# Attention scores in two 64-row tiles of 256 columns, issued in pairs of head groups

## The chip, the cores and the metric

The kernel runs on one core of one Trainium2 chip. The metric is the device time of one execution in microseconds (us); three executions of the kernel before gave 481.2, 481.64 and 482.29, median 481.64. The engines have short names in the profile: PE is TensorE's matmul, PEld its weight load, DVE is VectorE, ACT is ScalarE, POOL is GpSimd and SP is SyncE, which issues DMAs.

## The reference, cut to what matters

Two transformer-like layers work on `x` of shape (8, 128, 512). Layer 0 is an autocorrelation attention and a sparse feed-forward, layer 1 is a cross attention with 16 heads and a feed-forward by heads. The change touches the scores of layer 1's cross attention, for each of 8 batches, with 128 queries and 128 context rows:

```python
C_q = Q @ Wq_d
C_kv = K @ Wkv_d
CqWqk = (C_q @ W_qk).reshape(b, n, H, LKV)          # H = 16, LKV = 32
scores = jnp.einsum('bnhl,bkl->bhnk', CqWqk, C_kv) / jnp.sqrt(LKV)
attn = jax.nn.softmax(scores, axis=-1)
...
out = jnp.einsum('bhnk,bkhd->bnhd', attn, V_up)
```

So a head's scores contract over 32 values only, and every head uses the same `C_kv`.

## The kernel before, in words

The program is written by hand, engine by engine, with semaphores; the order on each engine is the order of its `step` function. Ten steps t = 0 to 9 form a software pipeline over the 8 batches. In step t, part **a** is layer 0's attention of batch t, part **b** is layer 0's feed-forward of batch t-1, part **c** is layer 1's cross attention of batch t-2, and part **d** (step 9 only) the first units of layer 1's feed-forward by heads. Steps 2 to 7 are a loop (`Fori`, two steps in its body) with a, b and c together; step 8 has b and c; step 9 has c and d. After step 9 the rest of the feed-forward by heads runs.

Part b splits its 1792 hidden columns into chunks q = 0 to 3 (512, 512, 512, 256). For a chunk, `hidden(q)` (L850) makes 12 matmuls, `masked_hidden(q)` (DVE, L1208) gates them, `hidden_T(q)` (PE, L769 by the helper `turn`) transposes, ACT copies the high half (`hT_hi`, L555), DVE computes the low half (`hT_lo`, `hidden_low`, L1278), and `ffn_out(q)` (L870) makes three passes of four matmuls: hT_hi by w2_hi, hT_hi by w2_lo, hT_lo by w2_hi. Its third pass waits for `hT_lo`. `gate_2(q)` (L840) is one matmul between these.

Part c keeps `ckv` as a block diagonal: head r of a group of four has its 32 rows and its 128 columns, and the rest is zero. So one matmul of 128 rows by 512 columns gives the scores of a group of four heads (`scores(k)`, L907, k = 0 to 3). Group k goes to PSUM bank 2 + k % 2; after that DVE takes the maximum of each head (`softmax_shift(k)`, L1230), ACT the exponentials (`probs(k)`, L590), PE the transposes (`probs_T(k)`, L769) into the same bank, and ACT copies these to SBUF (`probs_T(k)`, L597, which counts c_pT). `scores(2)` and `scores(3)` need the banks back, so they wait for the copies of groups 0 and 1. `attended` (L920) multiplies by the values: 16 matmuls of 128 rows by 32 columns of the array, four column groups in turn.

On PE the stretch of a loop step around the change is: hidden(1), scores(0), gate_2(2), scores(1), ffn_out(0), hidden(2), probs_T(0), weights_T of part a, probs_T(1), hidden_T(1), gate_2(3), scores(2), scores(3), ffn_out(1), probs_T(2), hidden_T(2), probs_T(3), weight_coefficients (L812), attended (L920), hidden(3). On DVE the same stretch is: top_nine of part a (L1121 to L1141), hidden_low(0), masked_hidden(1), softmax_shift(0) and (1), top_weights of part a, mask(2), softmax_shift(2) and (3), hidden_low(1), masked_hidden(2). In step 9 PE has scores(0), head_down(1), head_up(3), scores(1), head_up(4), probs_T(0), probs_T(1), scores(2), head_down(2), scores(3) (head_up is L945, head_down L953). SP reloads `qT`'s buffer with the next batch's context when all four groups have counted c_s.

Matmuls here are float32, which the profile records as two weight loads and two matmuls for each matmul of the program; the feed-forward's are float32r, one of each. In the profile's rows `128*128` is the tile of the array, the second pair the moving operand.

Of the kernel before, what the change touches and what calls it, by code (L numbers as in the profile page):

```python
# [1 line left out]

# [9 lines left out]
ALU = mybir.AluOpType  # L28
ACT = mybir.ActivationFunctionType
AX = mybir.AxisListType.X  # L30

P = 128
# [8 lines left out]
LQ, LKV, NH, HD = 64, 32, 16, 32  # L41
# [77 lines left out]
def build(nc, x, ctx_v, ctx_t, gates, c1r, c2r_in, w1_in, w2_in, wq_in, wqk_in, wkv_in, wv_in, up_in, down_in,  # L119
          perm, fwd_in, inv_in, ident_in, desc_in, out, scratch):  # L120
    es = ExitStack()
    with es:
        def sb(name, shape, dt=F32):
            return es.enter_context(nc.sbuf_tensor(name, shape, dt))
# [3 lines left out]
        def sig(name, per=1, base=0):  # L128
            return Signal(es.enter_context(nc.semaphore(name)), per, base, s_const)
# [56 lines left out]
        ckv = sb("ckv", [P, RG, P])  # L186
        qT = sb("qT", [P, CT, P])
# [3 lines left out]
        nsmax = sb("nsmax", [P, HG, RG])  # L191
        probs_all = sb("probs_all", [P, 2 + HG, D])
        pr = probs_all[:, 0:2, :].rearrange("p n (r t) -> p n r t", r=RG)
        prT = probs_all[:, 2:2 + HG, :]
        sums = sb("sums", [P, HG, RG])
# [7 lines left out]
        bank = [es.enter_context(nc.psum_tensor(f"bank{i}", [P, 512], F32)) for i in range(8)]  # L203
# [80 lines left out]
        c_s = sig("c_s", HG, 1)  # L284
# [3 lines left out]
        c_pT = sig("c_pT", HG)  # L288
# [218 lines left out]
        def _(act):  # L507
# [75 lines left out]
            def probs(k, s):  # L583
                act.wait_ge(*c_max.upto(s, k + 1))
                if k >= 2:
                    act.wait_ge(*c_pTp.upto(s, k - 1))
                else:
                    act.wait_ge(*c_x3Tp.upto(s - 1))
                for r in range(RG):
                    e = act.activation(pr[:, k % 2, r, :], bank[2 + k % 2][:, r * P:(r + 1) * P], ACT.Exp,  # L590
                                       bias=nsmax[:, k, r:r + 1], accum_out=sums[:, k, r:r + 1])
                e.then_inc(c_exp.sem, 1)

            def probs_T(k, s):
# [43 lines left out]
            def step(t, par, a, b, c):  # L638
# [56 lines left out]
                if c:  # L695
                    probs(0, sc)
                    probs(1, sc)
# [11 lines left out]
                if c:  # L709
                    probs(2, sc)  # L710
                    probs(3, sc)
# [53 lines left out]
        def _(pe):  # L765
# [68 lines left out]
            def gate_2(q, s):  # L834
                k0, n = CHUNKS[q]
                if first(s):
                    pe.wait_ge(s_lo.sem, len(c2_pieces))
                pe.wait_ge(*b_r.upto(s))
                pe.wait_ge(*b_eq.upto(s, q))
                pe.matmul(bank[5][:, 0:n], r_s[:], c2_s[:, k0:k0 + n], start=True, stop=True).then_inc(b_int.sem, 1)  # L840
# [56 lines left out]
                    m = pe.matmul(bank[3][:, k * P:(k + 1) * P], wqk[:, k * P:(k + 1) * P], cq[:], start=True, stop=True)  # L897
                m.then_inc(c_qTp.sem, 1)

            def scores(k, s):  # L900

                pe.wait_ge(*c_qT.upto(s))
                if k == 0:
                    pe.wait_ge(*c_v.upto(s))
                if k >= 2:
                    pe.wait_ge(*c_pT.upto(s, k - 1))
                pe.matmul(bank[2 + k % 2][:], qT[:, k, :], ckv[:].rearrange("p r t -> p (r t)"), start=True, stop=True)\  # L907
                    .then_inc(c_s.sem, 1)

            def probs_T(k, s):  # L910
                pe.wait_ge(*c_exp.upto(s, k + 1))
# [2 lines left out]
            def attended(s):  # L914

                pe.wait_ge(*c_pT.upto(s))
                for k in range(HG):
                    for r in range(RG):
                        h = RG * k + r
                        m = pe.matmul(bank[2][HD * r:HD * (r + 1), k * P:(k + 1) * P], va[:, HD * h:HD * (h + 1)],  # L920
                                      prT[:, k, r * P:(r + 1) * P], start=True, stop=True)
                m.then_inc(c_pv.sem, 1)

            def attended_T(s):
# [11 lines left out]
            def head_up(v):  # L936
                u, g, at = UNITS[v]
                pe.wait_ge(*m_wl.upto(g))
                pe.wait_ge(*m_xl.upto(v))
                for pair in range(2):  # L940
                    pe.wait_ge(*m_act.upto(v - 2, pair + 1))
                    for r in range(2):
                        passes = ((up_hi, gn_hi), (up_lo, gn_hi), (up_hi, gn_lo))
                        for j, (w, x) in enumerate(passes):
                            m = pe.matmul(up_bank(v, pair)[:, r * UT:(r + 1) * UT], w[:, g, 2 * pair + r, :], x[:, v, :],  # L945
                                          start=j == 0, stop=j == len(passes) - 1)
                    m.then_inc(m_up.sem, 1)
# [9 lines left out]
            def step(t, par, a, b, c):  # L957
                sa, sb_, sc = t, t - 1, t - 2
# [36 lines left out]
                if c:  # L995
                    scores(0, sc)
                if b:
                    gate_2(2, sb_)
                if d:
                    head_down(1)  # L1000
                    head_up(3)
                if c:
                    scores(1, sc)
                if d:
                    head_up(4)
                if b:
# [8 lines left out]
                if b:  # L1015
                    hidden_T(1, sb_)
                    gate_2(3, sb_)
                if c:
                    scores(2, sc)
                if d:  # L1020
                    head_down(2)
                if c:
                    scores(3, sc)
                if b:
                    ffn_out(1, sb_)
                if c:
# [7 lines left out]
                if c:  # L1034
                    attended(sc)
# [49 lines left out]
        def _(dve):  # L1085
# [141 lines left out]
            def softmax_shift(k, s):  # L1227

                dve.wait_ge(*c_s.upto(s, k + 1))
                dve.tensor_reduce(nsmax[:, k, :], bank[2 + k % 2][:].rearrange("p (r t) -> p r t", t=P), AX, ALU.max,  # L1230
                                  negate=True).then_inc(c_max.sem, 1)

            def divided(s):
# [231 lines left out]
```

## Time and profile before

| | |
|---|---|
| Runs (median; lowest to highest) | 481.64 us; 481.2 to 482.29 |
| Span of the profiled execution, all that the profile times | 481.6 us |
| PE, PEld busy | 412.6 us (86%), 297.3 us (62%) |
| DVE, ACT, POOL busy | 338.0 us (70%), 226.1 us (47%), 81.2 us (17%) |
| Mean granted clock of TensorE | 0.944 of full |
| Scores (L907), union of their time | 32.8 us in 64 records |

The profiled execution lies 0.04 us from the median of the runs. Busy time is a share of the whole span; which engine sets the end is read from the chain that ended last and, within a stretch, from which wait ends last.

### The profile page before, as it was taken

Reading aid. Unit: us, or ns where it says so; the run is one execution under the profiler, and the core shown is the slowest. Engines: PE = TensorE matmul, PEld = TensorE weight load, DVE = VectorE, ACT = ScalarE, POOL = GpSimd, SP = SyncE. Lnnn points to the kernel's source line nnn. Section 1 sums busy time; section 2 is a strip of 40 time slices with the busy share of each in tenths; the row PEclk is TensorE's granted clock in tenths of the full one; section 3 lists DMA queues with packets and bytes.
Section 4 is the critical chain, followed back from the end, with each engine's and each line's share of the span. In section 5 each row is a group of like instructions: output and inputs, shape, how many; then the busy total and the mean of one; then the engine's idle time right before and its main releaser. Section 6 shows DMA issues by size and latency. Waiting matters only on the chain.

```text
span 481.6 us, 7463 instructions
## 1 busy us (share of the span) xinstructions
PE 412.6 (86%) x2424; PEld 297.3 (62%) x2424; DVE 338.0 (70%) x840; ACT 226.1 (47%) x618; POOL 81.2 (17%) x102
## 2 busy tenths in 40 slices
PE   4156969899999996999999959999999899696985
PEld 1123746577667764776667648766776677573763
DVE  2753997689779875797789747986897684722531
ACT  5422423446273715453546153444553435487753
POOL 1755069100010011000200110002000400100153
PEclk9758988999999998899999997999999999898998
DMA  8441145001010101001102010021000551100242
GB/s 299 134 140 61 60 131 169 2 0 49 19 46 1 65 2 46 0 7 59 44 0 63 3 46 0 0 65 44 0 5 22 169 219 44 45 1 0 79 152 78
DMA packets 19103, 28.53 MB, mean 59 GB/s; under 512 B 1664, under 2 KB 10880, under 8 KB 19072
## 3 DMA queue, kind: packets, MB, share of 16 engines
q1 hardware_dynamic: 8496, 16.98, 11.1%
q0 software_dynamic: 1552, 6.42, 3.8%
q10 hardware_dynamic: 9024, 4.79, 3.2%
q8 instruction: 11, 0.18, 0.1%
q14 instruction: 20, 0.16, 0.1%
HBM read 22.02 MB, written 6.29 MB: 59 GB/s over the span
## 4 chain that ended last, share of the span: by engine, by line
PE 73%; DVE 11%; ACT 7%; issue 6%; POOL 1%; DMA 1%; DVEq 0%; ACTq 0%; POOLq 0%
PE bank L870 16%; PE bank L850 13%; PE bank L769 10%; PE bank L907 6%; PE bank L817 5%; PE bank L945 5%; PE bank L812 3%; PE bank L799 3%; PE bank L785 2%; PE bank L897 2%; PE bank L920 2%; DVE work L1149 2%; PE bank L953 1%; PE bank L886 1%; ACT work L521 1%
## 5 line engine op out<-in xcount | busy, mean ns | idle before, releaser
L443 POOL TENSOR_TENSOR vare<-mv,eps 128x1 f32<-128x1 f32 x32 | 6.4, 201 | 348.0 <-DVE mv L1101 348.0
L590 ACT ACTIVATE probs_all<-bank,nsmax 128x128 f32<-128x128 f32 x128 | 45.1, 377 | 36.9 <-DVE nsmax L1230 36.9
L555 ACT ACTIVATE hT_hi<-bank 128x512 fp32r<-128x512 f32 (+1 forms) x32 | 17.3, 542 | 89.2 <-PE bank L769 89.2
L870 PE MATMUL bank<-w_hi,hT_hi 128*128 128x512 f32 x112 | 41.4, 487 | 1.4 <-ACT hT_hi L555 1.1
L457 POOL TENSOR_TENSOR w_lo<-probs_all,w_hi 128x1024 fp32r<-128x1024 f32 x14 | 33.7, 2407 | 23.4 <-ACT w_hi L636 22.7
L850 PE MATMUL bank<-w_hi,x1T_hi 128*128 128x512 f32 (+1 forms) x128 | 35.5, 401 | 0.3 <-DVE x1T_lo L1271 0.3
L907 PE MATMUL bank<-ckv,qT 128*128 128x512 f32 x64 | 32.8, 612 | 0.0
L870 PE MATMUL bank<-w_hi,hT_lo 128*128 128x512 f32 x112 | 31.3, 396 | 1.4 <-DVE hT_lo L1278 1.4
L769 PE MATMUL bank<-ident,probs_all 128*128 128x128 f32 x192 | 29.1, 275 | 3.6 <-ACT probs_all L590 3.6
L850 PE MATMUL bank<-w_lo,x1T_hi 128*128 128x512 f32 (+1 forms) x128 | 32.2, 374 | 0.0
L1230 DVE TENSOR_REDUCE nsmax<-bank 128x4 f32<-128x512 f32 x32 | 21.5, 686 | 15.0 <-PE bank L907 14.1
L870 PE MATMUL bank<-w_lo,hT_hi 128*128 128x512 f32 x112 | 31.7, 400 | 0.0
L850 PE MATMUL bank<-w_hi,x1T_lo 128*128 128x512 f32 (+1 forms) x128 | 31.1, 365 | 0.0
L870 PEld LDWEIGHTS bank<-w_hi,hT_hi 128*128 128x128 f32 x112 | 20.8, 193 | 15.9 <-issue 11.7
L840 PE MATMUL bank<-c_s,r_s 128*128 128x512 f32 (+1 forms) x32 | 16.8, 524 | 14.5 <-DVE r_s L1179 13.5
L817 PE MATMUL bank<-work,inv 128*128 128x512 f32 x64 | 29.0, 595 | 0.0
L769 PEld LDWEIGHTS bank<-ident,probs_all 128*128 128x128 f32 x192 | 22.8, 141 | 8.7 <-ACT probs_all L590 5.1
L590 ACT ACTIVATION_READ_ACCUMULATOR probs_all<-bank,nsmax 128x1 f32 x128 | 27.6, 216 | 0.0
L1162 DVE TENSOR_TENSOR work<-bank,work 128x512 f32<-128x512 f32 x32 | 20.0, 685 | 10.7 <-PE bank L812 10.7
L850 PEld LDWEIGHTS bank<-w_hi,x1T_hi 128*128 128x128 f32 x128 | 22.1, 197 | 7.1 <-issue 3.6
L769 PE MATMUL bank<-ident,ffn 128*128 128x128 f32 x144 | 23.3, 281 | 3.8 <-DVE ffn L1105 3.5
L850 PEld LDWEIGHTS bank<-w_lo,x1T_hi 128*128 128x128 f32 x128 | 23.4, 196 | 4.5
(142 smaller groups left out, 964.1 us busy)
## 6 DMA issues: line engine op xcount, KB each, us to landing
probs_all<-in_w SPq DMA_DIRECT2D x14, 512.0 KB, 3.7
scratch<-probs_all ACTq DMA_DIRECT2D x16, 256.0 KB, 2.3
ctx_in<-in_ctx SPq DMA_DIRECT2D x8, 256.0 KB, 3.2
x_and_x<-in_x SPq DMA_DIRECT2D x8, 256.0 KB, 3.4
qT<-in_ctx_t SPq DMA_DIRECT2D x8, 256.0 KB, 2.6
probs_all<-in_c2r SPq DMA_DIRECT2D x2, 448.0 KB, 7.0
inv<-in_inv SPq DMA_DIRECT2D x1, 384.0 KB, 5.4
fwd<-in_fwd ACTq DMA_DIRECT2D x1, 256.0 KB, 3.9
```

Source lines behind the costliest of these rows:

```text
L457: i = pool.tensor_tensor(lo, raw, hi.bitcast(F32), ALU.subtract)
L555: act.activation(hT_hi[:, 0:n], bank[4][:, 0:n], ACT.Copy).then_inc(b_hT.sem, 1)
L590: e = act.activation(pr[:, k % 2, r, :], bank[2 + k % 2][:, r * P:(r + 1) * P], ACT.Exp, bias=nsmax[:, k, r:r + 1], accum_out=sums[:, k, r ...
L769: m = pe.transpose(dst[:, k * P:(k + 1) * P], src[:, k * P:(k + 1) * P], ident[:])
L817: m = pe.matmul(bank[1][:], inv[:, 2 + j, :], xo[:, j, :], start=j == 0, stop=j == 3)
L840: pe.matmul(bank[5][:, 0:n], r_s[:], c2_s[:, k0:k0 + n], start=True, stop=True).then_inc(b_int.sem, 1)
L850: m = pe.matmul(bank[6][:, 0:n], x[:, k, :], w[:, k, k0:k0 + n], start=j == 0, stop=j == len(passes) - 1)
L870: m = pe.matmul(bank[7][:], x[:, k * P:(k + 1) * P], w[:, k0 // P + k, :], start=q == 0 and j == 0, stop=q == nq - 1 and j == len(passes) - 1)
L907: pe.matmul(bank[2 + k % 2][:], qT[:, k, :], ckv[:].rearrange("p r t -> p (r t)"), start=True, stop=True)\
L945: m = pe.matmul(up_bank(v, pair)[:, r * UT:(r + 1) * UT], w[:, g, 2 * pair + r, :], x[:, v, :], start=j == 0, stop=j == len(passes) - 1)
L1162: m = dve.tensor_tensor(xo[:, 2 * j + k, :], bank[1 - j][:], kf[:, 2 * j + k, :], ALU.mult)
L1230: dve.tensor_reduce(nsmax[:, k, :], bank[2 + k % 2][:].rearrange("p (r t) -> p r t", t=P), AX, ALU.max, negate=True).then_inc(c_max.sem, 1)
```

## The change

Each group k was one matmul of the whole array. Now two groups are issued together as a pair: for each of two weight blocks c, two matmuls use one half b of the array's rows each (64 rows: two heads' 32 rows), with the 256 columns of these two heads, and write to bank 2 + b. So bank 2 + b holds, after the pair, heads 2b and 2b + 1 of both groups. DVE, ACT and `attended` index accordingly. The second pair waits for both copies (c_pT of 2) before its first matmul. In PE's order the scores of group 1 move ahead of gate_2(2), and those of group 2 move behind head_down(2) (step 9 only).

```diff
 # ACT, probs(k, s)
                 for r in range(RG):
+                    group, head = k // 2 * 2 + r // 2, k % 2 * 2 + r % 2
                     e = act.activation(pr[:, k % 2, r, :], bank[2 + k % 2][:, r * P:(r + 1) * P], ACT.Exp,
-                                       bias=nsmax[:, k, r:r + 1], accum_out=sums[:, k, r:r + 1])
+                                       bias=nsmax[:, group, head:head + 1], accum_out=sums[:, group, head:head + 1])
 # PE
-            def scores(k, s):
+            def scores(pair, s):
                 pe.wait_ge(*c_qT.upto(s))
-                if k == 0:
+                if pair == 0:
                     pe.wait_ge(*c_v.upto(s))
-                if k >= 2:
-                    pe.wait_ge(*c_pT.upto(s, k - 1))
-                pe.matmul(bank[2 + k % 2][:], qT[:, k, :], ckv[:].rearrange("p r t -> p (r t)"), start=True, stop=True)\
-                    .then_inc(c_s.sem, 1)
+                else:
+                    pe.wait_ge(*c_pT.upto(s, 2))
+                for c in range(2):
+                    for b in range(2):
+                        rows = slice(2 * LKV * b, 2 * LKV * (b + 1))
+                        m = pe.matmul(bank[2 + b][:, 2 * P * c:2 * P * (c + 1)], qT[rows, 2 * pair + c, :],
+                                      ckv[rows, 2 * b:2 * b + 2, :].rearrange("p r t -> p (r t)"), start=True, stop=True)
+                        if c == 1:
+                            m.then_inc(c_s.sem, 1)
 # PE, attended(s)
+                        j, at = k // 2 * 2 + r // 2, (k % 2 * 2 + r % 2) * P
                         m = pe.matmul(bank[2][HD * r:HD * (r + 1), k * P:(k + 1) * P], va[:, HD * h:HD * (h + 1)],
-                                      prT[:, k, r * P:(r + 1) * P], start=True, stop=True)
+                                      prT[:, j, at:at + P], start=True, stop=True)
 # PE, step
                     gate_2(2, sb_)
                 if d:
                     head_down(1)
                     head_up(3)
-                if c:
-                    scores(1, sc)
                 if d:
                     head_up(4)
...
                     gate_2(3, sb_)
-                if c:
-                    scores(2, sc)
                 if d:
                     head_down(2)
                 if c:
-                    scores(3, sc)
+                    scores(1, sc)
 # DVE, softmax_shift(k, s)
-                dve.tensor_reduce(nsmax[:, k, :], bank[2 + k % 2][:].rearrange("p (r t) -> p r t", t=P), AX, ALU.max,
+                p, b = k // 2 * 2, k % 2
+                dve.tensor_reduce(nsmax[:, p:p + 2, 2 * b:2 * b + 2],
+                                  bank[2 + b][:].rearrange("p (c r t) -> p c r t", c=2, t=P), AX, ALU.max,
                                   negate=True).then_inc(c_max.sem, 1)
```

## Rows read from the trace of the kernel before

**Rows 1.** The page's chain that ended last: shares by engine and by line.
```profile
PE 73%; DVE 11%; ACT 7%; issue 6%; POOL 1%; DMA 1%; DVEq 0%; ACTq 0%; POOLq 0%
PE bank L870 16%; PE bank L850 13%; PE bank L769 10%; PE bank L907 6%; PE bank L817 5%; PE bank L945 5%; PE bank L812 3%; PE bank L799 3%; PE bank L785 2%; PE bank L897 2%; PE bank L920 2%; DVE work L1149 2%; PE bank L953 1%; PE bank L886 1%; ACT work L521 1%
```

**Rows 2.** The chain in order of time, step 2: start us, us, what, count.
```profile
106.27 0.86 PE bank L907 x2
...
115.59 1.72 PE bank L907 x4
```

**Rows 3.** The same chain, step 2, around the column-tiled matmuls of L920.
```profile
121.38 1.72 PE bank L812 x4
123.09 1.01 PE bank L920 x32
124.10 1.61 PE bank L850 x12
```

**Rows 4.** Timeline: records running at 123.10; then PE behind L920. Start us, us.
```profile
123.02 0.32 PE L920 MATMUL bank<-probs_all,va 128*32 128x128 f32 x4
...
124.61 0.63 PE L850 MATMUL bank<-w_lo,x1T_hi 128*128 128x256 f32 x4
125.08 0.63 PE L850 MATMUL bank<-w_hi,x1T_lo 128*128 128x256 f32 x4
```

**Rows 5.** Timeline, low half and third pass of ffn_out(0), steps 2 and 7.
```profile
108.94 0.68 DVE L1278 TENSOR_TENSOR hT_lo<-bank,hT_hi 128x512 fp32r<-128x512 f32 x1
109.67 0.41 PEld L870 LDWEIGHTS bank<-w_hi,hT_lo 128*128 128x128 f32 x2
109.90 0.39 PE L870 MATMUL bank<-w_hi,hT_lo 128*128 128x512 f32 x1
...
351.18 0.68 DVE L1278 TENSOR_TENSOR hT_lo<-bank,hT_hi 128x512 fp32r<-128x512 f32 x1
...
352.16 0.62 PE L870 MATMUL bank<-w_hi,hT_lo 128*128 128x512 f32 x2
```

**Rows 6.** Timeline, the same place in step 1, where PE was idle before it.
```profile
61.34 0.68 DVE L1278 TENSOR_TENSOR hT_lo<-bank,hT_hi 128x512 fp32r<-128x512 f32 x1
...
62.07 0.73 PE L870 MATMUL bank<-w_hi,hT_lo 128*128 128x512 f32 x2 [1.42 <-DVE hT_lo L1278]
```

**Rows 7.** Timeline around the second pair's place, step 2.
```profile
115.07 0.60 ACT L597 ACTIVATE probs_all<-bank 128x512 f32<-128x512 f32 x1 [0.19 <-PE bank L769]
...
115.43 1.88 PE L907 MATMUL bank<-ckv,qT 128*128 128x512 f32 x4
...
116.53 1.51 DVE L1230 TENSOR_REDUCE nsmax<-bank 128x4 f32<-128x512 f32 x2
...
117.96 0.68 DVE L1278 TENSOR_TENSOR hT_lo<-bank,hT_hi 128x512 fp32r<-128x512 f32 x1
...
118.98 0.39 PE L870 MATMUL bank<-w_hi,hT_lo 128*128 128x512 f32 x1
```

**Rows 8.** Timeline around the second pair's place, step 8.
```profile
398.72 1.09 ACT L597 ACTIVATE probs_all<-bank 128x512 f32<-128x512 f32 x2 [3.41 <-PE bank L769]
...
403.09 1.08 PE L870 MATMUL bank<-w_hi,hT_lo 128*128 128x512 f32 x4
```

**Rows 9.** Step 9: a stretch's busy times (PEclk: granted clock), timeline, chain.
```profile
438.00:439.60 1.60, 1.60 (x2) 0.13 (x1) 0.00 (x0) 0.57 (x1) 0.00 (x0) 0.50 0.00 0
...
437.73 1.98 PE L907 MATMUL bank<-ckv,qT 128*128 128x512 f32 x2
...
439.63 1.08 PE L953 MATMUL bank<-ffn,c 128*32 128x256 f32 x8
440.47 0.37 ACT L590 ACTIVATE probs_all<-bank,nsmax 128x128 f32<-128x128 f32 x1 [1.90 <-DVE nsmax L1230]
440.65 1.19 PE L907 MATMUL bank<-ckv,qT 128*128 128x512 f32 x2
...
442.87 1.25 ACT probs_all L590 x7
```

## The prediction

> **What bounds the kernel now.** I read the chain that ended last first, by engine and line: PE holds 73% of it, and the scores, L907, 6%, some 28 us [rows 1]. So the scores look like PE time that sets the end, and a change that halves it looks like a gain. The same chain in order of time shows the price of one: two records, 0.86 us for a matmul of 512 columns, 3.44 us for the four of a step, in one unbroken run of PE [rows 2]. That view puts time on PE wherever PE was not idle, and so hides waits that end just as PE arrives. The timeline shows these. In ffn_out(0), behind the first two score matmuls, the third pass needs `hT_lo` from DVE. DVE ends it at 109.62, and the weight load that waits for it starts at 109.67; in step 7, the last of the six loop steps, DVE ends at 351.86 and the matmul follows 0.30 us later as in step 2 [rows 5]. DVE reaches that subtraction through its own queue (top_nine of part a), which no score matmul feeds. So at this place PE and DVE arrive together, and a PE that comes sooner waits for DVE. In ffn_out(1), behind the other two score matmuls, it is nearly so again: `hT_lo` ends at 118.64, its matmul runs at 118.98 [rows 7].
>
> I measure the changes against the profiled execution, whose span of 481.6 us is the median of the runs to 0.04 us; nothing has to be carried over.
>
> **The pair by itself.** A record of 512 columns takes 0.43 us on the path [rows 2], so one of 256 columns takes 0.215, and a pair is eight of these. If the two halves of the array's rows work at the same time, that is four after each other, 0.86 us against 1.72. That float32 tiles overlap is seen at L920, with tiles of 32 columns: four records run at once at 123.10 [rows 4], and 32 records take 1.01 us [rows 3], where eight rounds of 128 columns (a quarter of 0.43) are 0.86. I take it that row tiles do the same; no row shows one, so the other end of that bound is no overlap, 1.72.
>
> Going to tiles and back costs something at L920. The way in is 1.01 - 0.86 = 0.15. The way out stands in L850 behind it, 1.61 for 12 records [rows 3] where later ones of this shape go at 0.47 for four [rows 4]: 1.61 - 1.41 = 0.20. The new weight loads have 128 columns where those have 32, so I take 0.2 each way and put 0.1 more into the range. A pair is then 0.86 + 0.4 = 1.26, and saves 0.45. Were PE the bound, sixteen pairs would give 7 us. The Trainium skill (TensorEngine Tiling (Array Packing), Key Properties) says that a change of tiling mode drains the engine; rows 3 agree, with 0.35 us for both ways. Its section Theoretical Speedup gives up to 2x for a contraction of 64 or less; by that alone a pair would take 0.86, which changes only the pairs that PE bounds (step 8, below), and the forecast would be 0.4 us lower.
>
> **First pair, steps 2 to 7.** PE gets 0.45 us ahead and then stands before the third pass of ffn_out(0). How soon that starts when PE is idle shows in step 1: DVE ends at 62.02, the two matmuls take 0.73 from 62.07 [rows 6] against 0.62 when the weights were there before [rows 5]; so the stream starts 0.05 + 0.11 = 0.17 after DVE. Now it is 0.28 to 0.30 [rows 5]. PE gains 0.12 of its 0.45, and the rest is idle.
>
> **Second pair, steps 2 to 7.** It must wait for both copies. The second one ends at 115.67, and PE's first score matmul is at 115.43 now [rows 7]. Behind the waiting instruction stands all of ffn_out(1); nothing of it needs the bank, but PE runs in order. With the same 0.17 the pair streams from 115.84, or 115.72 with the 0.12 from before (PE's transposes and the copies move along). It ends at 116.58. A reduce starts some 0.2 after its last stream: four records at 0.43 from 115.43 end at 117.15, and the second reduce ends at 118.04 after 0.69 [rows 7], so it began at 117.35. Both maxima can therefore start at 116.78. DVE's first one starts now at 116.53, so it is 0.25 later; but the second, which now stands until 117.35, follows directly at 117.39, an operation being 0.61 behind the one before (117.35 to 117.96). `hidden_low` then starts at 118.00 against 117.96, ends at 118.68, and the matmul streams at 118.85 against 118.98. PE itself, with 0.2 for the way out and eight records at 0.23, is there at 118.6. So the step gains 0.13, and this already holds the 0.12 of the first pair: if that failed, it would be 0. ACT's exponentials of the second pair start 0.25 later; their transposes stand behind ffn_out(1) and cover it. Bounds for a loop step: a gain of 0.2 (waits a little shorter) to a loss of 0.1 (the second tile's weight load not hidden). Six steps: **-0.8**, from -1.2 to +0.6.
>
> **Step 8** has no part a, so DVE is early for ffn_out(0), and PE keeps the 0.45. The copies end at 399.81 [rows 8], now 0.45 sooner, 399.36. Stream from 399.53 to 400.39, first maximum at 400.59, `hidden_low` 1.22 later at 401.81, its end at 402.49, matmul at 402.66 against 403.09 [rows 8]: **-0.4**, from -0.6 to -0.2.
>
> **Step 9** is a chain of waits, and here the new order costs. Now scores(2) starts at 437.73, before head_down(2), and ACT's exponentials of group 2 start at 440.47, while scores(3) is still to come [rows 9]. After the change head_down(2) goes first, 1.02 us (439.63 to 440.65), to 438.75. The granted clock is 0.50 there, the 1.2 GHz level [rows 9], so the pair is 4 x 0.43 + 0.2 and ends at 440.7. The maxima start at 440.9, exponentials at 441.6; two groups of them take some 2.9 us (twice 1.25 for seven of eight, and the first ones [rows 9]), to 444.5. Now they end at 444.12. **+0.4**; at full clock the pair would end 0.86 sooner, so the range is -0.4 to +0.6. The first pair there replaces one group's 0.86 by about as much and stands between column-tiled matmuls; nothing.
>
> **Costed at nothing.** SP's reload of `qT` waits for the fourth count of c_s, and the next loads of context and `x` stand behind it in SP's queue; the count comes about 0.5 us sooner, and their readers are in the next step. POOL is not passed. The new addressing in DVE and ACT keeps the element counts; `attended` keeps its instructions. Eight more weight loads and matmuls a step load beside the streams, if the tiles overlap.
>
> Sum: -0.8 - 0.4 + 0.4 = -0.8, of which I keep -0.6, since most of the open costs are losses: **481.0 us**, the change's own range 479.6 to 482.4.
>
> **The rivals.** (1) The row tiles don't overlap: the change does not do what it says. A pair is 1.72 + 0.4 = 2.1, 0.4 more than now, and from an excess of zero on it decides, since DVE gives slack only to a PE that is early. The second pair adds the wait, 0.25 + 0.17 behind the present start, and the 0.4 less what of the switch lies in that wait: about 0.6. A loop step loses 1.0, six of them 6, step 8 as much, step 9 about 2 (the first pair now delays the gelu before its exponentials, the second takes 3.4 us at half clock): 491. Against it: L920's four at once [rows 4]. (2) The gain reaches the end, since DVE gets earlier by something that I do not see: 7 us less the wait of the second pair, 6 x 0.25: 476. Against it: DVE's end and the weight load 0.05 us apart [rows 5]. (3) The second pair bounds DVE: were its streams only partly beside each other, by 0.3 us or more, the maxima would start at 117.1, `hidden_low` 0.3 later than now, and each loop step would lose 0.15 to 0.3: 481.6 + 1.5 + 0.4 - 0.2 = 483.3.
>
> **How the numbers follow.** Forecast 0.77, no overlap 0.12, gain to the end 0.05, partly overlapped 0.06. What a measurement of this kernel can tell from no change is 0.2%, 0.96 us: faster is below 480.7, slower above 482.6. Of the forecast's 0.77, 0.27 lies below 480.7 (no loss in step 9, or 0.2 in each loop step), 0.05 above 482.6. Faster 0.27 + 0.05 = 0.32; slower 0.05 + 0.12 + 0.06 = 0.23; same 0.45. The range 479.6 to 483.3 leaves out rivals 1 and 2 and a little.
>
> **What would show it.** A pair of eight records on the path for about 0.9 us in the timeline of the scores, with two at once: right; eight records 0.21 apart: rival 1. PE idle some 0.3 us before the third pass of ffn_out(0), with DVE's `hT_lo` as what ended it, in steps 2 to 7, and DVE's times there unchanged: the main step right; that idle missing and DVE earlier: rival 2. PE idle before the second pair until the second copy's end. In step 9 the first exponential of group 2 at about 1.1 us later within its step, the last at about 0.4. It is wrong if the maxima wait for the second pair by more than 0.3 us, or if the loop's length changes by more than 0.2 us a step with the tiles at work side by side.

## The result and the profile after

The changed kernel takes 486.05 us (median of four runs, 484.32 to 486.63) beside 481.97 for the kernel before on the same chip: a ratio of 1.0083, 95% interval 1.0061 to 1.0106. It is slower by about 4 us, outside the predicted range. Ratios leave out executions of over 1.5% above the fastest of their kernel (two of the last experiment's twelve). Line numbers have moved: scores are L895 now, `ffn_out` L855, `gate_2` L825, `turn` L754, `attended` L911, `hT_lo` L1267, `softmax_shift` L1218, the exponentials L575, the copies L582, `head_up` L936, `head_down` L944.

The profiled execution has a span of 484.8 us and a mean granted clock of 0.931, before 481.6 and 0.944. The chain that ended last, by engine and by line, answers to [rows 1]:

```profile
PE 67%; DVE 13%; ACT 9%; issue 7%; POOL 1%; DMA 1%; DVEq 0%; ACTq 0%; POOLq 0%
PE bank L855 16%; PE bank L835 11%; PE bank L754 9%; PE bank L802 5%; PE bank L936 5%; PE bank L797 3%; PE bank L784 3%; PE bank L895 3%; PE bank L770 2%; DVE work L1136 2%; PE bank L911 2%; PE bank L882 2%; PE bank L944 1%; PE bank L871 1%; DVE work L1113 1%
```

The scores fell from 6% to 3%, as meant, and DVE and ACT took over what PE gave up (11 to 13%, 7 to 9%). So the tiles work; the time went elsewhere. The timeline of step 2 answers to [rows 5, 7], that of step 8 to [rows 8]. The first row shows the records that run at 107.10; in brackets stand the idle time before a group and what ended it:

```profile
106.94 0.49 PE L895 MATMUL bank<-ckv,qT 64*128 64x256 f32 x2
...
106.94 1.13 PE L895 MATMUL bank<-ckv,qT 64*128 64x256 f32 x8
...
109.66 0.68 DVE L1267 TENSOR_TENSOR hT_lo<-bank,hT_hi 128x512 fp32r<-128x512 f32 x1
...
110.40 0.76 PEld L855 LDWEIGHTS bank<-w_hi,hT_lo 128*128 128x128 f32 x4 [0.47 <-DVE hT_lo L1267]
110.40 1.20 PE L855 MATMUL bank<-w_hi,hT_lo 128*128 128x512 f32 x4
...
115.69 0.60 ACT L582 ACTIVATE probs_all<-bank 128x512 f32<-128x512 f32 x1 [0.19 <-PE bank L754]
...
116.44 1.13 PE L895 MATMUL bank<-ckv,qT 64*128 64x256 f32 x8 [0.22 <-ACT probs_all L582]
...
117.57 1.29 DVE L1218 TENSOR_REDUCE nsmax<-bank 128x4 f32<-128x512 f32 x2 [0.23 <-PE bank L895]
...
118.78 0.68 DVE L1267 TENSOR_TENSOR hT_lo<-bank,hT_hi 128x512 fp32r<-128x512 f32 x1
...
119.51 1.19 PE L855 MATMUL bank<-w_hi,hT_lo 128*128 128x512 f32 x4
...
399.37 1.29 DVE L1218 TENSOR_REDUCE nsmax<-bank 128x4 f32<-128x512 f32 x2 [4.23 <-PE bank L895]
...
400.58 0.68 DVE L1267 TENSOR_TENSOR hT_lo<-bank,hT_hi 128x512 fp32r<-128x512 f32 x1
...
401.32 1.20 PE L855 MATMUL bank<-w_hi,hT_lo 128*128 128x512 f32 x4
```

Two records run at once, and eight take about 1.1 us. Behind the first pair PE's weight load stands idle 0.47 us for `hT_lo`, which DVE ends at 110.34; behind the second, DVE's maxima wait for PE. Both are what the prediction described. In the waits of the whole run the weight loads of the third passes, of all chunks together, now wait 14 times for DVE, 6.9 us in all; before it was once, 1.9 us.

The steps of the pipeline, cut at the first record of `attended` and of step 9's queries (L897 before, L882 after), show where the time went. The half-clock column is the time with a granted clock of 0.50, the 1.2 GHz level:

| Stretch | Before, us | at half clock | After, us | at half clock |
|---|---|---|---|---|
| start to `attended` of step 2 | 123.02 | 27.3 | 123.67 | 30.7 |
| `attended`, step 2 to step 7 | 242.27 | 13.7 | 240.33 | 10.2 |
| `attended`, step 7 to step 8 | 40.88 | 0 | 40.52 | 0 |
| to the queries of step 9 | 19.48 | 6.8 | 18.70 | 3.4 |
| to `attended` of step 9 | 19.86 | 3.4 | 21.32 | 10.0 |
| to the end | 36.06 | 3.2 | 40.25 | 12.9 |

Up to step 9's queries the changed kernel is 2.4 us ahead, part of it since the clock stood at half for 3.4 us less (44.3 against 47.8). Then it loses 1.46 us in step 9 and 4.2 us after it, where it issues the same instructions as before. The windows show the clock there (columns: stretch, its length, the busy time of PE, PEld, DVE, ACT and POOL, then the granted clock):

```profile
423.21:434.54 11.33, 8.71 (x75) 6.94 (x73) 2.53 (x5) 10.56 (x31) 0.00 (x0) 1.00 0.01 1
434.54:444.53 9.99, 6.36 (x28) 3.53 (x28) 2.27 (x5) 5.36 (x22) 0.00 (x0) 0.50 0.00 0
444.53:451.61 7.08, 6.36 (x56) 4.97 (x56) 2.72 (x5) 3.58 (x6) 0.55 (x2) 0.50 0.01 2
```

The clock is at half for 17.07 us on end, from 434.54 to 451.61. Before, it was at half from 437.40 to 440.81, 3.4 us, around the scores of [rows 9]. The timeline of step 9 shows what PE did ahead of the fall and in the stretch:

```profile
433.48 0.66 PE L754 MATMUL bank<-ident,probs_all 128*128 128x128 f32 x4 [2.07 <-ACT probs_all L575]
434.88 1.11 PE L754 MATMUL bank<-ident,probs_all 128*128 128x128 f32 x4 [0.74 <-ACT probs_all L575]
435.92 1.08 PE L944 MATMUL bank<-ffn,c 128*32 128x256 f32 x8
436.94 2.08 PE L895 MATMUL bank<-ckv,qT 64*128 64x256 f32 x8
...
439.05 1.29 DVE L1218 TENSOR_REDUCE nsmax<-bank 128x4 f32<-128x512 f32 x2 [9.65 <-PE bank L895]
439.77 0.37 ACT L575 ACTIVATE probs_all<-bank,nsmax 128x128 f32<-128x128 f32 x1 [3.15 <-DVE nsmax L1218]
...
441.33 1.11 PE L754 MATMUL bank<-ident,probs_all 128*128 128x128 f32 x4 [2.32 <-ACT probs_all L575]
442.73 1.11 PE L754 MATMUL bank<-ident,probs_all 128*128 128x128 f32 x4 [0.29 <-ACT probs_all L575]
444.53 1.93 PE L911 MATMUL bank<-probs_all,va 128*32 128x128 f32 x32 [0.69 <-ACT probs_all L582]
447.18 1.12 PE L754 MATMUL bank<-ident,x2n 128*128 128x128 f32 x4 [0.72 <-ACT x2n L586]
```

In the kernel before, the stretch at half clock and PE's waits were:

```profile
437.40:440.81 3.41, 3.41 (x15) 1.00 (x12) 0.69 (x1) 1.05 (x4) 0.00 (x0) 0.50 0.00 0
...
432.01 1.02 PE L907 MATMUL bank<-ckv,qT 128*128 128x512 f32 x2
...
435.68 0.66 PE L769 MATMUL bank<-ident,probs_all 128*128 128x128 f32 x4 [1.22 <-ACT probs_all L590]
437.08 0.86 PE L769 MATMUL bank<-ident,probs_all 128*128 128x128 f32 x4 [0.74 <-ACT probs_all L590]
...
442.03 0.66 PE L769 MATMUL bank<-ident,probs_all 128*128 128x128 f32 x4 [0.19 <-ACT probs_all L590]
444.16 0.66 PE L769 MATMUL bank<-ident,probs_all 128*128 128x128 f32 x4 [1.48 <-ACT probs_all L590]
```

The pair takes 2.08 us here against 1.13 in the loop, four transposes 1.11 against 0.66, the 32 records of `attended` 1.93. PE's four waits for the exponentials add up to 5.4 us; before they were 3.6.

### The profile page after: what moved, and what is told of

Same layout as the page of the kernel before. It is cut to its first block, busy times and chain, and to the rows that moved or that the text cites. A ratio compares the mean times of both kernels' runs of the same rounds, so it can differ in the third digit from the quotient of the medians.

```text
span 484.8 us, 7583 instructions
## 1 busy us (share of the span) xinstructions
PE 412.3 (85%) x2488; PEld 300.2 (62%) x2488; DVE 337.5 (70%) x840; ACT 225.4 (46%) x618; POOL 81.2 (17%) x102
## 4 chain that ended last, share of the span: by engine, by line
PE 67%; DVE 13%; ACT 9%; issue 7%; POOL 1%; DMA 1%; DVEq 0%; ACTq 0%; POOLq 0%
PE bank L855 16%; PE bank L835 11%; PE bank L754 9%; PE bank L802 5%; PE bank L936 5%; PE bank L797 3%; PE bank L784 3%; PE bank L895 3%; PE bank L770 2%; DVE work L1136 2%; PE bank L911 2%; PE bank L882 2%; PE bank L944 1%; PE bank L871 1%; DVE work L1113 1%
## 5 line engine op out<-in xcount | busy, mean ns | idle before, releaser
L575 ACT ACTIVATE probs_all<-bank,nsmax 128x128 f32<-128x128 f32 x128 | 45.1, 378 | 40.9 <-DVE nsmax L1218 40.9
L855 PE MATMUL bank<-w_hi,hT_hi 128*128 128x512 f32 x112 | 36.7, 444 | 1.4 <-ACT hT_hi L539 1.1
L754 PE MATMUL bank<-ident,probs_all 128*128 128x128 f32 x192 | 30.3, 283 | 5.4 <-ACT probs_all L575 5.4
L855 PE MATMUL bank<-w_hi,hT_lo 128*128 128x512 f32 x112 | 32.7, 408 | 1.7 <-DVE hT_lo L1267 1.4
L855 PE MATMUL bank<-w_lo,hT_hi 128*128 128x512 f32 x112 | 31.8, 401 | 0.0
L1218 DVE TENSOR_REDUCE nsmax<-bank 128x4 f32<-128x512 f32 x32 | 20.6, 685 | 15.5 <-PE bank L895 15.5
L754 PEld LDWEIGHTS bank<-ident,probs_all 128*128 128x128 f32 x192 | 23.7, 146 | 10.9 <-ACT probs_all L575 7.0
L575 ACT ACTIVATION_READ_ACCUMULATOR probs_all<-bank,nsmax 128x1 f32 x128 | 27.7, 217 | 0.0
L855 PEld LDWEIGHTS bank<-w_hi,hT_hi 128*128 128x128 f32 x112 | 20.2, 193 | 11.9 <-issue 7.3
L825 PE MATMUL bank<-c_s,r_s 128*128 128x512 f32 (+1 forms) x32 | 14.7, 460 | 14.3 <-DVE r_s L1166 13.2
L855 PEld LDWEIGHTS bank<-w_hi,hT_lo 128*128 128x128 f32 x112 | 20.2, 190 | 10.7 <-DVE hT_lo L1267 6.9
L754 PE MATMUL bank<-ident,ffn 128*128 128x128 f32 x144 | 23.2, 281 | 3.8 <-DVE ffn L1092 3.6
```

Of the source, the lines that this page charges most:

```text
L754: m = pe.transpose(dst[:, k * P:(k + 1) * P], src[:, k * P:(k + 1) * P], ident[:])
L855: m = pe.matmul(bank[7][:], x[:, k * P:(k + 1) * P], w[:, k0 // P + k, :], start=q == 0 and j == 0, stop=q == nq - 1 and j == len(passes) - 1)
L1218: dve.tensor_reduce(nsmax[:, p:p + 2, 2 * b:2 * b + 2], bank[2 + b][:].rearrange("p (c r t) -> p c r t", c=2, t=P), AX, ALU.max, negate=Tr ...
```

## The experiments

Each kernel was timed beside the kernel before on its own chip, over five rounds; a "tail" below is the stretch from step 9's queries to the end, which is 55.92 us with 6.6 at half clock before and 61.57 with 22.9 after. Tails and times at half clock are read from one profiled execution of each kernel, ratios from all runs.

**Tiles in steps 2 to 8 alone.** Step 9 keeps whole matmuls and the order of before; DVE, ACT and `attended` choose their indices alike.

```diff
-                if c:
+                if c and not d:
                     scores(0, sc)
+                if d:
+                    whole_scores(0, sc)
...
+                    whole_scores(1, sc)
                     head_up(4)
...
                 if d:
+                    whole_scores(2, sc)
                     head_down(2)
+                    whole_scores(3, sc)
-                if c:
+                if c and not d:
                     scores(1, sc)
```

> The changed kernel with step 9 alone put back (whole 128-row matmuls of 512 columns and the old order there); steps 2 to 8 keep the paired tiles. Theory (the loss is made in step 9: the exponentials start later, PE idles more between them, the granted clock stays at half and the work behind it runs at half clock): the loss goes away, ratio to the kernel before 0.996 to 1.000, half clock in step 9 for about 3.4 us as before, attended to the end of the program as long as before. Rival (the tiles themselves cost, by switching in each step): the loss stays, ratio 1.006 or more.

Measured: 481.18 us (12 runs), ratio 0.9974 [0.9948, 1.0001]. The loss is gone without the pairs of step 9, and what is left, an interval that just reaches no change, is about the small gain forecast for steps 2 to 8. The profiled execution happens to be the longest of the twelve (485.15, clock 0.938; the shortest is 478.46 at 0.950): even in the old order step 9's tail can have 12.2 us at half clock.

**Tiles in step 9 alone**, with the new order there; steps 2 to 8 as before.

```diff
-                if c:
+                if d:
                     scores(0, sc)
+                if c and not d:
+                    whole_scores(0, sc)
...
+                if c and not d:
+                    whole_scores(2, sc)
+                    whole_scores(3, sc)
                 if d:
                     head_down(2)
-                if c:
                     scores(1, sc)
```

> The kernel before with the paired tiles and the new order in step 9 alone. Theory (step 9 makes the loss): ratio 1.006 to 1.012, half clock for 10 us or more from about the second softmax half of step 9. Rival (the tiles cost in each step): ratio within 0.002 of 1.

Measured: 485.69 us, ratio 1.0074 [1.0044, 1.0103]; tail 58.62 us with 15.7 at half clock. Step 9 by itself holds the loss.

**The order and the waits alone**, with whole 128-row matmuls everywhere.

```diff
-                    pe.wait_ge(*c_pT.upto(s, k - 1))
+                    pe.wait_ge(*c_pT.upto(s, 2))
...
                     scores(0, sc)
+                    scores(1, sc)
...
+                if d:
+                    head_down(2)
                 if c:
                     scores(2, sc)
-                if d:
-                    head_down(2)
-                if c:
                     scores(3, sc)
```

> The new order and the new wait (two groups together, the second pair behind both copies, in step 9 behind head_down(2)) with the whole 128-row matmuls of before, no tiles. Theory: each loop step loses about 0.4 us, since the second maximum starts at about 117.8 in place of 117.35 and hidden_low behind it; step 9 loses as in the changed kernel or more; ratio 1.010 to 1.018. So the tiles give back what the order costs in the loop. Rival (the tiles cost): ratio below the changed kernel's 1.008.

Measured: 488.03 us, ratio 1.0121 [1.0096, 1.0146]. A loop step, from part a's first matmul to `attended`, takes 22.01 us against 21.555 before: six times 0.45 is 2.7 us, the price of the common wait without the tiles. Tail 60.00 us with 11.8 at half clock. The order, then, loses in step 9 without any tile.

**The second pair ahead of head_down(2)**, so that scores don't stand behind it.

```diff
                 if c:
                     scores(1, sc)
+                if d:
+                    head_down(2)
...
-                if d:
-                    head_down(2)
```

> The changed kernel with the second pair ahead of head_down(2) in step 9, all else as changed. Theory by order alone: the exponentials of group 2 start about 1 us sooner than in the changed kernel, and the chain up to attended is 0.5 to 1.5 us shorter; if the clock then comes back after one window as before, ratio 0.998 to 1.002; if it stays at half, 1.004 to 1.008, and then the pairing itself (both waits and both maxima together, PE idle behind them) is what holds the clock down, not head_down's place.

Measured: 485.21 us, ratio 1.0074 [1.0045, 1.0103]; half clock from 434.86 to 451.93, as long as in the changed kernel. The exponentials of group 2 start 4.39 us after those of group 1 end, in place of 5.03, and from the queries to `attended` it is 20.45 us in place of 21.32; the ratio lies among those of the changed kernel, 1.0083 here and 1.0055 in a later run. The place of head_down(2), on which the prediction put its step 9 term, is a small part of the cost at most.

**TensorE kept busy in step 9.** The changed kernel with 27 useless matmuls into a free bank, 8 and 4 of them ahead of and between the first pair's transposes, 11 and 4 at the second's. Nothing reads what they write.

```diff
+            def keep_busy(n):
+                pe.wait_ge(*m_act.upto(3))
+                for _ in range(n):
+                    pe.matmul(bank[4][:, 0:UT], up_hi[:, 0, 0, :], gn_hi[:, 0, :], start=True, stop=True)
...
                     head_up(4)
+                    keep_busy(8)
                 if c:
                     probs_T(0, sc)
+                if d:
+                    keep_busy(4)
```

> The changed kernel with 27 matmuls of no use (128x256, to a bank that nothing reads) put into PE's waits of step 9: 8 behind head_up(4), 4 behind probs_T(0), 11 behind the second pair, 4 behind probs_T(2). They add work and move none. Theory (the loss is the granted clock, which stays at half because PE stands idle between the exponentials): the half-clock stretch shrinks from 17 us to under 7 us, the work from the second pair to attended and behind it goes at full speed, and the time falls to a ratio of 0.996 to 1.002 in spite of the added work. Rival (the loss is the later exponentials, a chain of ACT, DVE and PE, and the clock only accompanies it): the ratio stays at 1.006 to 1.010 or rises.

Measured: 478.45 us (11 runs), ratio 0.9916 [0.9891, 0.9942]: more work on PE, about 8 us less than the changed kernel, and faster than either expectation. Its step 9, in the timeline of PE (L930 are the useless ones):

```profile
429.07 1.12 PE L930 MATMUL bank<-w_hi 128*128 128x256 f32 x8
431.31 0.66 PE L754 MATMUL bank<-ident,probs_all 128*128 128x128 f32 x4 [1.11 <-ACT probs_all L575]
431.72 0.72 PE L930 MATMUL bank<-w_hi 128*128 128x256 f32 x4
432.71 0.66 PE L754 MATMUL bank<-ident,probs_all 128*128 128x128 f32 x4 [0.27 <-ACT probs_all L575]
433.29 0.64 PE L949 MATMUL bank<-ffn,c 128*32 128x256 f32 x8
434.14 1.14 PE L895 MATMUL bank<-ckv,qT 64*128 64x256 f32 x8 [0.21 <-ACT probs_all L582]
435.21 1.58 PE L930 MATMUL bank<-w_hi 128*128 128x256 f32 x11
437.56 0.66 PE L754 MATMUL bank<-ident,probs_all 128*128 128x128 f32 x4 [0.78 <-ACT probs_all L575]
...
440.31 1.08 PE L911 MATMUL bank<-probs_all,va 128*32 128x128 f32 x32 [0.69 <-ACT probs_all L582]
```

and its windows, from the queries to `attended` and from there to the end:

```profile
421.01:440.31 19.30, 15.80 (x131) 12.47 (x129) 4.80 (x10) 15.96 (x52) 0.00 (x0) 1.00 0.00 1
440.31:476.36 36.05, 27.23 (x280) 20.48 (x280) 12.36 (x28) 18.88 (x36) 12.52 (x14) 0.96 0.31 103
```

PE still waits for ACT at each of the transposes, but the clock is 1.00 all through step 9, the pair takes 1.14 us, and what follows takes 36.05 us as in the kernel before. The exponentials of group 2 start 3.44 us after those of group 1 end (5.03 in the changed kernel), though work was put ahead of them: their delay was itself mostly the clock's.

**Useful work in the second wait.** The changed kernel with head_up(5), which stood behind the transposes, between the second pair and probs_T(2).

```diff
+                if d:
+                    head_up(5)
                 if c:
                     probs_T(2, sc)
...
                 if d:
-                    head_up(5)
                     head_down(3)
```

> The changed kernel with head_up(5) (12 matmuls that PE has to do anyhow behind attended) moved into the wait behind the second pair. Theory (clock): the same as with the idle matmuls but smaller if only one of the waits is filled, plus 1.4 us of work taken from behind attended: ratio 0.997 to 1.004. Rival (chain): only the moved 1.4 us are gained, ratio about 1.005.

Measured: 481.10 us, ratio 0.9975 [0.9954, 0.9997]; half clock from 433.32 to 436.73 in step 9, tail 57.68 us with 8.7. The clock falls at the same place but comes back.

**Both waits filled with step 9's own work**, on the first experiment's kernel (tiles in steps 2 to 8) and on the kernel before: head_down(2) between the transposes of groups 0 and 1, scores(3) right behind scores(2), head_up(5) behind probs_T(2).

```diff
                     probs_T(0, sc)
+                if d:
+                    head_down(2)
...
                     whole_scores(2, sc)
-                    head_down(2)
                     whole_scores(3, sc)
...
                     probs_T(2, sc)
+                if d:
+                    head_up(5)
```

> Paired tiles in steps 2 to 8, whole matmuls in step 9, and step 9's order filled: head_down(2) between probs_T(0) and probs_T(1), scores(3) directly behind scores(2), head_up(5) between probs_T(2) and probs_T(3). Expected by the theory: the 0.0026 of the loop's tiles plus 1 us from scores(3) being earlier plus 1 to 1.5 us of work in the wait, ratio 0.989 to 0.995. Rival: step 9's order is worth nothing on the path, ratio 0.996 to 0.999.

> The kernel before with the same filled order of step 9 and no tiles: the control for the kernel with tiles in the loop. Expected: 0.002 to 0.004 above that one, ratio 0.992 to 0.998.

Measured: 478.60 us (6 runs), ratio 0.9909 [0.9876, 0.9942], with the tiles; 482.25, ratio 0.9992 [0.9972, 1.0013], without, a miss above its range. Neither has half clock between step 9's queries and `attended`; the tails are 54.42 us (1.4 at half clock) and 55.84 (5.5). So filling gives little to a step 9 that had lost little. The 0.008 between the two is more than the 0.002 to 0.004 expected, and part of it is the clock: five of the six runs with tiles stand at a mean granted clock of 0.948 to 0.955, and no run of the other kernel above 0.948; the two profiled executions, both at 0.945, took 482.00 and 482.84 us.

**The control for the kept-busy kernel**: 22 useless matmuls (8, 4, 2, 8) in step 9 of the kernel before and of the first experiment's kernel; and the changed kernel once more beside them.

```diff
                     head_up(4)
+                    keep_busy(8)
...
                     probs_T(0, sc)
+                if d:
+                    keep_busy(4)
...
+                if d:
+                    keep_busy(2)
                 if c:
                     probs_T(2, sc)
+                if d:
+                    keep_busy(8)
```

> The kernel before with 22 useless matmuls of 128x256 (8, 4, 2, 8) in the waits of TensorE in step 9: the control for e5, which gained against the kernel before. If the clock is what step 9 turns on, it is full through step 9 here too (the kernel before has 3.4 us at half there), and the time falls by 1.5 to 3 us: ratio 0.994 to 0.997, less than the 0.9916 of e5, the rest of which belongs to the tiles. If all of e5's gain over the kernel before was the clock, the ratio is 0.990 to 0.993. If the useless matmuls only delay what stands behind them, it is 1.000 to 1.004.

> The kernel of e1 (tiles in steps 2 to 8, step 9 whole and in the order of before) with the same 22 useless matmuls. It differs from e5 in step 9's scores alone, at a full clock in both. If step 9's pairs in themselves cost or gain little, as the sum had it, it stands within 0.3% of e5: ratio 0.989 to 0.994. If the pairs in step 9 are a loss without the clock too, it is below e5 by more than that. Against e9 it gives the tiles of steps 2 to 8: 0.5 to 1.5 us, so a ratio 0.001 to 0.003 under e9's.

> The changed kernel again, on the chip and beside the runs that e9 and e10 have. The clock stands at half in step 9 for over 10 us in its profile again, and the ratio is 1.006 to 1.010. If the long stretch was chance of the first profile, it is as short as in the kernel before, and the ratio is 0.998 to 1.002.

Measured: 481.34, ratio 0.9969 [0.9946, 0.9992]; 479.68, ratio 0.9911 [0.9877, 0.9946]; 485.8, ratio 1.0055 [1.0033, 1.0077], with the clock at half from 433.95 to 451.02 again. The last is a little less than expected; the long stretch is no chance of one profile. With the clock full through step 9, whole matmuls in the old order (tail 54.54, 2.1 at half) and pairs in the new one (55.35, 3.1) differ by 0.8 us in the tail. All of it lies between the queries and `attended`, where the clock is full in both (18.49 and 19.29 us; behind it 36.05 and 36.06): the exponentials of group 2 start 2.58 us after those of group 1 end with whole matmuls, 3.44 with pairs. The two ratios, 0.9911 and 0.9916, do not tell these kernels apart. Against the control the tiles of steps 2 to 8 should have given 0.001 to 0.003 and gave 0.006. The trace finds 0.40 us of that at a full clock in both (`attended` of step 7 to that of step 8, 40.89 and 40.49). From there to the end both issue the same instructions, and the control takes 76.01 us with 12.2 at half clock, the other 73.34 with 5.5: the clock again. Whether the tiles ahead moved it there, these runs don't show.

**The changed kernel, filled with its own work**: head_down(2) between the first pair's transposes, head_up(5) between the second's.

```diff
                     probs_T(0, sc)
+                if d:
+                    head_down(2)
...
-                if d:
-                    head_down(2)
                 if c:
                     scores(1, sc)
...
                     probs_T(2, sc)
+                if d:
+                    head_up(5)
```

> The changed kernel with step 9's own work put into its waits in place of useless matmuls: head_down(2) between the two transposes of the first pair, head_up(5) between those of the second. All scores stay in tiles. If the pairs lose in step 9 by the idle time that they leave and the clock that goes with it, the clock is at half for no more than 7 us from step 9's queries to the end of the kernel (22.9 us in the changed kernel, 3.1 in e5), that stretch takes 54 to 57 us in place of 61.6, and the ratio is 0.989 to 0.996. If the pairs themselves are the loss there, the stretch stays above 59 us and the ratio above 1.002.

Measured: 483.42 us, ratio 0.9994 [0.9967, 1.0022], between the two expectations and a miss for both. The windows of its step 9 and of what follows:

```profile
423.03:445.82 22.79, 16.66 (x116) 13.03 (x114) 4.80 (x10) 15.90 (x52) 0.00 (x0) 0.78 0.00 1
445.82:481.58 35.76, 25.93 (x268) 19.00 (x268) 12.34 (x28) 18.88 (x36) 12.52 (x14) 0.96 0.31 104
...
434.39:444.63 10.24, 7.00 (x33) 5.67 (x30) 2.27 (x5) 4.72 (x21) 0.00 (x0) 0.50 0.00 0
```

The wait of 2.07 us before the first transposes is still there, and the clock falls behind it at 434.39; it is back at 444.63, before `attended`, and what follows takes 35.76 us. A wait of 2.29 us before the transposes of group 2 is there too, as head_up(5) stands behind these. Its runs issue the same instructions, and their times go with the clock: five at a mean granted clock of 0.944 take 481.25 to 482.86 us, four at 0.940 take 483.39 to 484.2, one at 0.927 takes 487.25.

## Why the prediction was wrong, point by point

The prediction was 481.0 us in a range to 483.3, with 0.23 on slower. The way in which it came out slower was none of its rivals.

**The pair by itself: right.** On the chain that ended last the first pair of step 2 and the record of gate_2 behind it are, after (two rows) and before (the third):

```profile
107.01 1.06 PE bank L895 x8
108.07 0.43 PE bank L825
...
107.13 0.23 PE bank L840
```

Eight records take 1.06 us, 0.2 more than the 0.86 of four rounds, and the record behind takes 0.2 more than before. So a pair costs 1.26 with the way in and the way out, as forecast: the scores of groups 0 and 1 together with gate_2 went from 1.95 us to 1.50 on the chain. Second pairs take 1.13 without the way out. Rival 1, no overlap, is out: two records run at once. The Trainium skill (TensorEngine Tiling (Array Packing), Key Properties) states that different tiles can run weight loads and matmuls in parallel; the x2 row at 107.10 agrees for float32 in two tiles of 64 rows.

**The loop: the mechanism was right, the gain smaller.** The third pass of ffn_out(0) waits for DVE, as said, and rival 2 is out. From the copy's end, 116.29, the second pair starts 0.15 later (0.17 forecast); its maxima start 1.13 after that (1.06); `hT_lo` follows 1.21 after the maxima (1.22). `attended` comes 0.08 us sooner within its loop step (21.475 after the first matmul of part a's correlations, 21.555 before) where 0.13 was forecast: six steps give 0.5 us, not 0.8. Rival 3 would have cost 0.15 to 0.3 a step. One sum on the way is off by little: 0.05 + 0.11 is 0.16, not 0.17.

**Step 8: right.** Forecast 0.4 us; from `attended` of step 7 to that of step 8, at a full clock in both, it is 40.88 before and 40.52 after, 0.36 less.

**Step 9: the step that failed.** From step 9's queries to the end the profiled execution lost 5.65 us, 1.46 in step 9 and 4.19 behind it. The prediction put +0.4 us there, with "The granted clock is 0.50 there, the 1.2 GHz level [rows 9], so the pair is 4 x 0.43 + 0.2", and of the first pair, that it "stands between column-tiled matmuls; nothing". Two things were wrong in these sentences. First, scores(1) had stood between head_up(3) and head_up(4), next to a wait of PE for the exponentials. With its 0.86 us gone from there, the idle time before the first transposes is 2.07 us; in the kernel before it is 1.22. The second pair removes another such filling: head_down(2) and scores(3) had run while ACT worked on group 2, and now 2.32 us stand idle before its transposes, where it was 0.19. Second, the clock was taken as a price on the pair alone, given by where the trace of before had it. It is a state that lasts: it stayed at half for 17 us, through `attended` and head_up, and with another 3.4 us at half, from 468.67, the unchanged part after step 9 took 4.2 us longer. By its own signs, the first exponential of group 2 comes 1.73 us later within the step and the last 1.0, where 1.1 and 0.4 were forecast.

What the runs show for this: the loss goes with the pairs of step 9 (the first two experiments); it is there with the order alone, without tiles (third); it stays when head_down(2) goes behind the pair (fourth); and it goes away when the same pairs, in the same order, stand among useless matmuls that keep the clock up (fifth). Over the kernels the tail broadly follows its time at half clock:

| Kernel | Tail, us | at half clock, us |
|---|---|---|
| tiles in steps 2 to 8, step 9 filled | 54.42 | 1.4 |
| the same tiles, step 9 with useless matmuls | 54.54 | 2.1 |
| changed, kept busy | 55.35 | 3.1 |
| before, filled with its own work | 55.84 | 5.5 |
| before | 55.92 | 6.6 |
| before, step 9 with useless matmuls | 55.95 | 5.3 |
| changed, head_up(5) in the wait | 57.68 | 8.7 |
| tiles in steps 2 to 8 alone | 58.41 | 12.2 |
| changed, filled with its own work | 58.56 | 13.1 |
| tiles in step 9 alone | 58.62 | 15.7 |
| second pair ahead of head_down(2) | 60.00 | 20.6 |
| changed, both profiles | 61.57 | 22.9 |

From the first to the last row 7.15 us go with 21.5 us more at half clock, a third of a microsecond for each; the kernel with whole matmuls in the new order (60.00, 11.8) lies 2 us above that line, and its pairs of groups are longer at any clock, which may be why. With a full clock, in the kept-busy kernel, step 9 from the queries to `attended` takes 19.29 us against 19.86 before, 3.4 of these at half clock: 0.57 less, where the prediction's own end for a full clock was -0.4. So it sized the waits fairly; the clock's answer to them was missing. The pairs and their order aren't free there either: whole matmuls in the old order, at a full clock too, take 18.49.

**The span and the runs.** The prediction set the profiled span of 481.6 beside the median of the runs, 481.64, and carried nothing over. In the later runs a run's time is 1.8 us above its own span (486.63 and 484.8 for the changed kernel), so the profiled execution of before stood some 1.7 us above its median. That doesn't move a forecast made of differences. But it shows that a trace has its half-clock stretches where one execution had them, and that a run's mean clock doesn't tell its time alone: among the runs of the kernel before beside the kept-busy one, nine at 0.943 take 481.16 to 482.37 us and two at 0.944 take 483.31 and 483.41.

**Open.** What makes the clock fall at one of these places and not at the next was not settled: it fell behind a wait of 2.07 us in the changed kernel, and in the kernel before behind waits of 1.22 and 0.74, for a shorter time; the first experiment's kernel, with the old step 9, has runs at 0.950 and at 0.938. From the end of head_up(4) to the fall PE had nothing but waits and transposes in both kernels (431.41 to 434.54, before 434.46 to 437.40); whether the transposes have a part in it was not tested. In the kernel with the order alone the same two waits of 2.07 and 0.74 us were over 1.0 us before the clock fell. With the clock's cause open, the 0.9911 and 0.9909 of the best kernels can't be split cleanly: some 0.9 us of their gain (0.5 and 0.36) is the tiles' by the trace, and the rest lies in stretches at half clock that moved. No run held the clock fixed.

Three versions beat both kernels, the one before by 0.8 to 0.9%: tiles in steps 2 to 8 with step 9's own work in its waits (0.9909), the same tiles with useless matmuls (0.9911), and the changed kernel kept busy (0.9916). The first does no useless work. The changed kernel with head_up(5) in the wait (0.9975) is only just ahead of the kernel before.

## What to carry to other kernels

Halving an engine's work pays only where that engine ends last: here a pair saved PE 0.45 us, 7 us over the sixteen, and this bought 0.9 us by the trace, as DVE or a copy ended the wait at most places. When short blocks are pulled together, look at where they came from: a block that fills a wait of TensorE is worth more than its own time if the granted clock is at stake behind it. Read the granted clock of the stretch after the edit, not only of the edited place, and when a chain of waits has to be, try other work of that engine in them, and read the clock again: it helped the kernel with tiles in steps 2 to 8 and the changed one, in part, and gave nothing to the kernel before.

## What the runs showed of the hardware

The clock stood at half for 17.07 us while PE was far from idle: it was busy for 6.36 of 9.99 us in the first part of that stretch and for 6.36 of 7.08 in the second. The longest wait ahead of the fall was 2.07 us. The Trainium skill (TensorE: Matmul & The Clock Gate, A second HAM failure mode: psum-queue depth-cycling) tells of a kernel whose short pauses between groups of matmuls take the clock down again and again; the granted clock of 0.50 among these waits agrees, but here it fell once and stayed for 17.07 us.

Matmuls that compute nothing of use can make a kernel faster: 27 of them, 4.1 us of PE in four groups, took the ratio from 1.0083 to 0.9916, some 8 us.

Two float32 tiles of 64 rows run side by side: eight records of 256 columns take 1.06 us, and 1.26 with the 0.2 that the record behind them loses to the way back, against 1.72 for the four of 512 that they replace.
